# Reordered attention prologue: two load queues, q projected from raw xT, exponentials ahead of the weight splits

### What does this kernel compute?

```python
def attention(x, wq, wk, wv, wo, bo):              # x = layernorm(input), 16 heads of 8
    q, k, v = heads(x @ wq.T), heads(x @ wk.T), heads(x @ wv.T)
    qf, kf = elu(q) + 1.0, elu(k) + 1.0
    denom = sum(qf * sum(kf over tokens)) + 1e-6
    kv = einsum('bhsd,bhse->bhde', kf, v)
    out = einsum('bhsd,bhde->bhse', qf, kv) / denom
    return merge_heads(out) @ wo.T + bo

x = x + attention(layernorm(x), ...)               # x: 4 x 1024 x 128
x = x + moe(layernorm(x), ...)                     # 8 experts, top 2, hidden 256, exact gelu
```

### What does the change do?

Loads are issued from two queues: the second half of the tokens, the key weights and the second half of xT move to ScalarE's. The bias column comes by a load of its own. Key and query weights are centered into one bank and copied once. q is projected from raw xT; rstd is spread over partitions by four transposes of a broadcast column, copied to SBUF by ScalarE, and multiplied into q on VectorE. The exponential of the first half of the keys works on Relu(-k). On ScalarE all exponentials now stand ahead of the first weight split, and the copies of the reciprocals' columns come there from VectorE. Key features of two pairs are summed by TensorE instead of by GpSimd. The reciprocals are spread by transposes in place of matmuls with the identity.

```diff
@@ -135,8 +133,8 @@
         bank = [ctx.enter_context(nc.psum_tensor(f"bank{i}", [P, HW], F32)) for i in range(8)]
         wo_sb = smalls_sb[:, SMALLS:SMALLS + D]
 
-        wkc_ps, wqc_ps, wvoc_ps = bank[0][:, 0:D], bank[5][:, 0:D], bank[7][:, D:3 * D]
-        xsT_ps, q_ps = [bank[3], bank[6]], bank[4]
+        w_kq_ps, wvoc_ps = bank[0][:, 0:2 * D], bank[7][:, D:3 * D]
+        rstd_ps, q_ps = bank[3], bank[4]
         k_ps = [bank[1], bank[2]]
         knT_ps, kvT_ps, w_ps = bank[5][:, 0:D], bank[5][:, D:2 * D], bank[5][:, 2 * D:4 * D]
         ksum_ps = bank[6][:, 0:1]
...
@@ -239,12 +237,11 @@
         def _(sp):
             half = OWN * D
             sp.dma_start(x_sb[:, 0:OWN, :].rearrange("p j d -> p (j d)"), x_tok[:, 0:half]).then_inc(s["x_own_in"], 16)
-            sp.dma_start(wk_sb[:, :], wkT).then_inc(s["wk_in"], 16)
+            sp.dma_start(w_attn_sb[:, 0:D], w_attn[:, 0:D]).then_inc(s["wq_in"], 16)
             sp.dma_start(xT_sb[:, 0:HW], xT[:, 0:HW]).then_inc(s["xT_own_in"], 16)
-            sp.dma_start(x_sb[:, OWN:TILES, :].rearrange("p j d -> p (j d)"), x_tok[:, half:2 * half]).then_inc(s["x_other_in"], 16)
-            sp.dma_start(xT_sb[:, HW:2 * HW], xT[:, HW:2 * HW]).then_inc(s["xT_other_in"], 16)
-            sp.dma_start(w_attn_sb[:, :], w_attn).then_inc(s["w_attn_in"], 16)
+            sp.dma_start(w_attn_sb[:, D:3 * D], w_attn[:, D:3 * D]).then_inc(s["w_attn_in"], 16)
             sp.dma_start(smalls_sb[:, :], smalls).then_inc(s["small_in"], 16)
+            sp.dma_start(wk_sb[:, D:D + 1], wkT[:, D:D + 1], allow_slow_non_contiguous=True).then_inc(s["bo_in"], 16)
             sp.dma_start(w1_sb[:, :], w1T).then_inc(s["w1_in"], 16)
             sp.dma_start(w2_sb[:, :], w2T).then_inc(s["w2_in"], 16)
 
@@ -301,17 +298,19 @@
                 pool.wait_ge(s["var_done"], h + 1)
                 g.tensor_tensor(rstd1[:, t], var_eps[:, t], minus_half[:, :], ALU.pow).then_inc(s["rstd1_done"], 1)
 
-            pool.wait_ge(s["rstd1_done"], 2)
-            g.tensor_tensor(xs[:, OWN:TILES, :], x_sb[:, OWN:TILES, :],
-                            rstd1[:, OWN:TILES].unsqueeze(2).broadcast_to([P, OWN, D]), ALU.mult).then_inc(s["xs_other"], 1)
+            def scaled_tokens(h):
+                t = slice(h * OWN, (h + 1) * OWN)
+                pool.wait_ge(s["rstd1_done"], h + 1)
+                g.tensor_tensor(xs[:, t, :], x_sb[:, t, :], rstd1[:, t].unsqueeze(2).broadcast_to([P, OWN, D]), ALU.mult)\
+                    .then_inc(s["xs_done"], 1)
+
+            scaled_tokens(0)
+            pool.wait_ge(s["k_done"], 2)
+            g.tensor_scalar(k_pos[:, :, :], k_sb[:, OWN:TILES, :], 0.0, None, ALU.max).then_inc(s["k_pos_done"], 1)
+            scaled_tokens(1)
 
             pool.wait_ge(s["kf_done"], 1)
             g.tensor_tensor(kf_pairs[:, 0:2, :], kf[:, 0:2, :], kf[:, 2:4, :], ALU.add).then_inc(s["kf_own_pairs"], 1)
-            pool.wait_ge(s["kf_own_pairs"], 1)
-            g.tensor_tensor(kf_own[:, :], kf_pairs[:, 0, :], kf_pairs[:, 1, :], ALU.add).then_inc(s["kf_own_done"], 1)
-            pool.wait_ge(s["kf_other_pairs"], 1)
-            g.tensor_tensor(kf_other[:, :], kf_pairs[:, 2, :], kf_pairs[:, 3, :], ALU.add).then_inc(s["kf_other_done"], 1)
-
 
             for whole, hi, lo, hi_done, lo_done in ((w1_sb, w1_hi, w1_lo, w1_hi_done, "w1_lo_done"),
                                                     (w2_sb, w2_hi, w2_lo, w2_hi_done, "w2_lo_done")):
@@ -351,47 +350,52 @@
                 act.wait_ge(s["w2_in"], 16)
                 A.activation(w2_hi[:, part(n)], w2_sb[:, part(n)], ACT.Copy).then_inc(w2_hi_done[n], 1)
 
-            act.wait_ge(s["wkc_ps_done"], 1)
-            A.activation(wkc[:, :], wkc_ps, ACT.Copy).then_inc(s["wkc_done"], 1)
+            half = OWN * D
+            act.dma_start(x_sb[:, OWN:TILES, :].rearrange("p j d -> p (j d)"), x_tok[:, half:2 * half]).then_inc(s["x_other_in"], 16)
+            act.dma_start(wk_sb[:, 0:D], wkT[:, 0:D]).then_inc(s["wk_in"], 16)
+            act.dma_start(xT_sb[:, HW:2 * HW], xT[:, HW:2 * HW]).then_inc(s["xT_other_in"], 16)
+
+            act.wait_ge(s["w_kq_ps_done"], 1)
+            A.activation(w_kq[:, :], w_kq_ps, ACT.Copy).then_inc(s["w_kq_done"], 1)
+
+            act.wait_ge(s["rstd_ps_done"], 1)
+            A.activation(rstd_rows[:, :], rstd_ps[:, :], ACT.Copy).then_inc(s["rstd_rows_done"], 1)
+            act.wait_ge(s["k_done"], 1)
+            A.activation(exp_k[:, 0:OWN, :], k_sb[:, 0:OWN, :], ACT.Relu, scale=-1.0).then_inc(s["neg_k_done"], 1)
+            act.wait_ge(s["neg_k_done"], 1)
+            A.activation(exp_k[:, 0:OWN, :], exp_k[:, 0:OWN, :], ACT.Exp, scale=-1.0).then_inc(s["exp_k_done"], 1)
+            act.wait_ge(s["k_done"], 2)
+            A.activation(exp_k[:, OWN:TILES, :], k_sb[:, OWN:TILES, :], ACT.Exp).then_inc(s["exp_k_done"], 1)
+            act.wait_ge(s["q_done"], 1)
+            A.activation(exp_q[:, :], q_sb[:, :], ACT.Exp).then_inc(s["exp_q_done"], 1)
 
             act.wait_ge(s["xT_own_in"], 16)
+            act.wait_ge(s["bo_in"], 16)
             A.activation(x_boT[:, :], xT_sb[:, 0:HW], ACT.Identity, bias=wk_sb[:, D:D + 1]).then_inc(s["x_boT_done"], 1)
-
-            act.wait_ge(s["rstd1_done"], 1)
-            for j in halves[0]:
-                last = A.activation(xs[:, j, :], x_sb[:, j, :], ACT.Copy, scale=rstd1[:, j:j + 1])
-            last.then_inc(s["xs_own"], 1)
-
-            def exp_keys(h):
-                t = slice(h * OWN, (h + 1) * OWN)
-                act.wait_ge(s["k_done"], h + 1)
-                A.activation(exp_k[:, t, :], k_sb[:, t, :], ACT.Exp).then_inc(s["exp_k_done"], 1)
-
-            exp_keys(0)
-
-            for h in range(2):
-                act.wait_ge(s["xsT_ps_done"], h + 1)
-                A.activation(xsT[:, cols(2 * h, 2)], xsT_ps[h][:, PAIR], ACT.Copy).then_inc(s["xsT_done"], 1)
-            act.wait_ge(s["wqc_ps_done"], 1)
-            A.activation(wqc[:, :], wqc_ps, ACT.Copy).then_inc(s["wqc_done"], 1)
-            exp_keys(1)
-            w1_upper(0)
-            act.wait_ge(s["q_ps_done"], 1)
-            A.activation(exp_q[:, :], q_ps[:, :], ACT.Exp).then_inc(s["exp_q_done"], 1)
 
             act.wait_ge(s["wvoc_ps_done"], 1)
             A.activation(wvoc[:, :], wvoc_ps, ACT.Copy).then_inc(s["wvoc_done"], 1)
 
             A.activation(unused[:, :], ln_eps[:, :], ACT.Sqrt)
+            w1_upper(0)
             act.wait_ge(s["knT_ps_done"], TILES)
             A.activation(knT[:, :], knT_ps, ACT.Copy).then_inc(s["knT_done"], 1)
             w1_upper(2)
-            w1_upper(3)
+
+            def reciprocal_columns(h):
+                heads = slice(h * OWN // 2 * NH, (h + 1) * OWN // 2 * NH)
+                act.wait_ge(s["rden_done"], h + 1)
+                A.activation(rden_rows[:, cols(2 * h, 2)].rearrange("p (n e) -> p n e", e=DH),
+                             rden[:, heads].unsqueeze(2).broadcast_to([P, OWN // 2 * NH, DH]), ACT.Copy).then_inc(s["rden_rows_done"], 1)
+
+            reciprocal_columns(0)
+            reciprocal_columns(1)
             def output_weights(n, done):
                 act.wait_ge(s["w_ps_done"], done)
                 A.activation(w_both[:, cols(n)], w_ps[:, cols(n)], ACT.Copy).then_inc(s["w_done"], 1)
 
             output_weights(1, 1)
+            w1_upper(3)
             w2_upper(0)
             w2_upper(1)
             output_weights(0, 2)
@@ -466,29 +470,29 @@
                 V.tensor_tensor(k_sb[:, t, :], k_ps[h][:, :].rearrange("p (j d) -> p j d", d=D),
                                 rstd1[:, t].unsqueeze(2).broadcast_to([P, OWN, D]), ALU.mult).then_inc(s["k_done"], 1)
 
-            def key_above_zero(h):
-                dve.wait_ge(s["k_done"], h + 1)
-                V.tensor_scalar(k_pos[:, half_tiles[h], :], k_sb[:, half_tiles[h], :], 0.0, None, ALU.max).then_inc(s["k_pos_done"], 1)
-
             def key_features(h):
+
                 t = half_tiles[h]
                 dve.wait_ge(s["exp_k_done"], h + 1)
-                dve.wait_ge(s["k_pos_done"], h + 1)
-                V.scalar_tensor_tensor(kf[:, t, :], exp_k[:, t, :], 1.0, k_pos[:, t, :], ALU.min, ALU.add)\
-                    .then_inc(s["kf_done"], 1)
+                if h == 0:
+                    V.scalar_tensor_tensor(kf[:, t, :], k_sb[:, t, :], 0.0, exp_k[:, t, :], ALU.max, ALU.add).then_inc(s["kf_done"], 1)
+                else:
+                    dve.wait_ge(s["k_pos_done"], 1)
+                    V.scalar_tensor_tensor(kf[:, t, :], exp_k[:, t, :], 1.0, k_pos[:, :, :], ALU.min, ALU.add).then_inc(s["kf_done"], 1)
 
             scale_keys(0)
-            key_above_zero(0)
             scale_keys(1)
+            dve.wait_ge(s["rstd_rows_done"], 1)
+            dve.wait_ge(s["q_ps_done"], 1)
+            V.tensor_tensor(q_sb[:, :], q_ps[:, :], rstd_rows[:, :], ALU.mult).then_inc(s["q_done"], 1)
             key_features(0)
-            key_above_zero(1)
             key_features(1)
             dve.wait_ge(s["kf_done"], 2)
```

(86 more changed lines are left out.)

### Where does the old version spend its time?

How to read it: one execution, slowest core, us unless ns; L and a number is a source line. 1 busy time by engine, 2 the same in 40 slices (tenths; PEclk the granted TensorE clock), 3 DMA queues, 4 the chain that set the end, 5 groups by cost and what they waited for, 6 DMA issues and landing times.

```text
span 57.9 us, 809 instructions; the slowest of 8 cores (55.6 to 58.6 us)
## 1 busy us (share of the span) xinstructions
PE 46.0 (79%) x239; PEld 39.3 (68%) x239; DVE 42.6 (74%) x105; ACT 30.5 (53%) x59; POOL 35.6 (61%) x53
## 2 busy tenths in 40 slices
PE   3948856999997679996999999999999997833000
PEld 3926836998878569945998787888888884632000
DVE  0053097197298973568969799999999999999930
ACT  4401844085698062349939999999995910000000
POOL 5854208528833999900970837979978069954810
PEclk9999999999999965699999999999999999999955
DMA  0568999999000000000000004799796300000013
GB/s 0 180 184 218 246 271 311 323 345 294 40 0 0 6 11 0 0 0 0 0 0 0 0 11 127 218 308 194 130 146 204 127 0 0 0 0 0 6 67 114
DMA packets 2788, 5.91 MB, mean 102 GB/s; under 512 B 320, under 2 KB 992, under 8 KB 2528
## 3 DMA queue, kind: packets, MB, share of 16 engines
q1 hardware_dynamic: 2784, 5.87, 36.9%
HBM read 5.59 MB, written 0.28 MB: 101 GB/s over the span
## 4 chain that ended last, share of the span: by engine, by line
PE 26%; POOL 16%; DVE 16%; ACT 13%; DMA 11%; issue 9%; SPq 3%; DVEq 0%; POOLq 0%; ACTq 0%
POOL hidden_lo L233 16%; DMA xT_sb<-xT 11%; ACT hidden L424 8%; PE bank L713 4%; DVE rden_rows L517 3%; ACT hidden_hi L344 3%; DVE weighted_y L639 3%; DVE hidden_hi L583 3%; DVE acc L656 2%; PE bank L783 2%; PE bank L771 2%; PE bank L735 2%; DVE exp_q L489 2%; PE bank L740 2%; PE bank L818 2%
## 5 line engine op out<-in xcount | busy, mean ns | idle before, releaser
L233 POOL TENSOR_TENSOR hidden_lo<-hidden,hidden_hi 128x512 fp32r<-128x512 f32 x10 | 15.3, 1551 | 6.2 <-DVE hidden_hi L583 4.2
L320 POOL TENSOR_TENSOR w_lo<-w_sb,w_hi 128x512 fp32r<-128x512 f32 x8 | 10.1, 1283 | 4.8 <-ACT w_hi L352 2.9
L424 ACT ACTIVATE hidden<-bank,smalls_sb 128x512 f32<-128x512 f32 x16 | 10.3, 684 | 1.8 <-PE bank L822 1.8
L818 PE MATMUL bank<-xn_hi,w_hi 128*128 128x512 f32 (+1 forms) x20 | 7.3, 364 | 0.6 <-ACT xn_hi L413 0.6
L857 PE MATMUL bank<-hidden_lo,w_hi 128*128 128x512 f32 (+1 forms) x20 | 5.9, 362 | 1.5 <-POOL hidden_lo L233 1.3
L819 PE MATMUL bank<-xn_hi,w_lo 128*128 128x512 f32 (+1 forms) x20 | 7.0, 348 | 0.0
L854 PE MATMUL bank<-hidden_hi,w_lo 128*128 128x512 f32 (+1 forms) x20 | 6.8, 347 | 0.0
L822 PE MATMUL bank<-xn_lo,w_hi 128*128 128x512 f32 (+1 forms) x20 | 6.7, 345 | 0.0
L853 PE MATMUL bank<-hidden_hi,w_hi 128*128 128x512 f32 (+1 forms) x20 | 6.7, 345 | 0.0
L344 ACT ACTIVATE hidden_hi<-hidden 128x512 fp32r<-128x512 f32 x10 | 6.1, 629 | 0.2
L639 DVE SCALAR_TENSOR_TENSOR weighted_y<-bank,smalls_sb,combine_all 128x512 f32<-128x512 f32 (+1 forms) x10 | 6.2, 632 | 0.0
(11 more groups left out here) (132 smaller groups left out, 96.3 us busy)
## 6 DMA issues: line engine op xcount, KB each, us to landing
combine_all<-combine_dram SPq DMA_DIRECT2D x8, 256.0 KB, 6.0
w_sb<-w1T SPq DMA_DIRECT2D x1, 1024.0 KB, 9.1
w_sb<-w2T SPq DMA_DIRECT2D x1, 1024.0 KB, 11.3
x_sb<-x_tok SPq DMA_DIRECT2D x2, 256.0 KB, 3.9
xT_sb<-xT SPq DMA_DIRECT2D x2, 256.0 KB, 5.3
out<-acc SPq DMA_DIRECT2D x2, 128.0 KB, 1.8
w_attn_sb<-w_attn SPq DMA_DIRECT2D x1, 192.0 KB, 6.4
smalls_sb<-smalls SPq DMA_DIRECT2D x1, 80.0 KB, 6.1
```

Of the source, the lines that this page charges most:

```text
L233: engine.tensor_tensor(hidden_lo[:, i % SPLITS, c, :], hidden[:, i % DEPTH, c, :], hidden_hi[:, i % SPLITS, c, :].bitcast(F32), ALU.subtract)\
L320: g.tensor_tensor(lo[:, part(n)], whole[:, part(n)], hi[:, part(n)].bitcast(F32), ALU.subtract)\
L424: A.activation(hidden[:, i % DEPTH, c, :], h_ps[h_set(i)][c][:, :], ACT.Gelu, bias=smalls_sb[:, k:k + 1])\
L818: T.matmul(dst, w1_hi[:, chunk(i, c)], xn2_hi[:, t], start=True, stop=False)
```

### How fast was the old version?

| | us |
|---|---|
| time, median (2 runs) | 61.19 |
| time of the profiled execution | 60.48 |
| its span, core 7 / core 6 (page) | 58.6 / 57.9 |
| spans of the eight cores | 55.6 to 58.6 |
| PE busy, page | 46.0 (79%) |
| DVE busy | 42.6 (74%) |
| POOL busy | 35.6 (61%) |
| ACT busy | 30.5 (53%) |
| granted clock of core 7, 12 to 15 / 15 to 18 / 18 to 21 / 21 to 24 / 24 to 27 us | 1.00 / 0.82 / 0.50 / 0.54 / 1.00 |

### What did the forecast say?

The prediction took the attention part, a serial chain over five engines up to the denominators, as what changes; 1.5 + 0.6 + 0.2 = 2.3 us, so 61.2 to 58.9 us, range 57.5 to 60.3 us.

### Did it help?

The edit cost 3.8% of the run time.

The changed kernel takes 63.52 us (median of 11 runs, 62.49 to 64.53), the kernel before beside it 61.1 us (10 runs). The ratio is 1.038, with a 95% interval of 1.031 to 1.045: slower. Ratios leave out runs in which one die was disturbed; medians don't, so the two can differ by one or two per cent.

A forecast was written before the change was run, and what follows sets the result against it.

The forecast's parts named there:

- an earlier start of the denominators: Attention part: the denominators were to start near 16.5 us, 1.5 us earlier.
- the move of loads to a second queue: Token loads: two queues bring both halves side by side, first statistics later and second earlier, counted as zero.
- a wait ahead of q's exponential: ScalarE: q's exponential stands behind a weight split awaiting w1; putting the split behind all exponentials removes a 2.2 us wait.
- the later splits absorbed: Expert part: GpSimd idles 1.96 us before its first hidden split, so later weight splits cost nothing.
- strongest way to the other side: Shared bandwidth delays the first token half by 1.8 us and experts starve: about 62.6 us; chance of slower 0.05.
- starved experts: Expert part, in the case for a slower kernel: the later weight splits leave the experts waiting; no size of its own.
- The exponential of q: Attention chain: exp_q near 13.2 us instead of 15.29, after about 0.7 us of new scaling on VectorE.
- The transposes: Behind the denominators: spreading reciprocals costs 0.60 us for four instead of 1.06 us, twice on the chain, about 0.6 us together.
- a better clock: Whole kernel: 0.2 us gained from a better clock while the chain is denser.
- The expert part: After attention: it should shift as a whole, with GpSimd's 1.96 us of idle time taking up the later weight splits.

### Why was the prediction wrong?

It forecast 58.9 us by an earlier start of the denominators (the sums that divide the attention output); they start 2.7 us later, and the kernel takes 63.5 us against 61.1. Its main steps failed: it counted the move of loads to a second queue as zero, it took a wait ahead of q's exponential on one core for a wait of the kernel, and it let the denominators follow that exponential by 3.3 us where 5.4 us pass.

**The main cause: the loads.** The prediction counted the second load queue as zero: "the first statistics come later and the second earlier". It looked only at the tokens. The keys need xT, and xT's own half landed at 6.4 us before (issued at 1.7, 4.7 us to landing, slowest core) and lands at 8.4 us now (6.7 us). The other half of xT, wanted later, is now in flight beside it, and the second half of the tokens is now ahead of it; which of them weighs more was not tried. The two halves of xT land within 0.2 us of each other, 0.5 us ahead of where the later one landed before. The own keys start at 8.8 instead of 6.8 us, and what follows up to the denominators comes later with them: with the loads back on one queue in the old order, the changed kernel starts the denominators 2.05 us earlier, at 18.2 us. In time, that kernel is 1.3 us above the kernel before by the medians (61.5 against 60.2 us); the changed kernel is 2.4 and 3.1 us above it on two other chips. The Trainium skill, "DMA: Bandwidth & Descriptors", section "Issuing engines are not separate DMA queues", says that DMAs from different engines run on the same 16 DMA engines and interleave, and that only issue time is saved; the landing times of this trace, 6.7 and 6.9 us for the halves of xT, agree with it. The prediction had named this as its strongest way to the other side, with 62.6 us, and gave it too little: the chance of slower was 0.05. It also lumped it with starved experts, which did not happen.

**The second cause: VectorE behind GpSimd.** The prediction moved the first weight split out of the way of q's exponential and called the later splits absorbed. It did not ask what the moved split would meet. ScalarE's upper part now ends just ahead of ksum_heads, the sum of key features laid out by heads; GpSimd's lower part starts, and ksum_heads, 0.23 us of work, takes 1.24 us ahead of the denominators on all eight cores, on the slowest ending 0.04 us behind the split. With GpSimd's splits held until ksum_heads is done, it takes 0.23 us and the denominators start 0.9 us earlier. The experts gain less: the wait then falls on VectorE ahead of the reciprocals, which start 1.48 us behind the denominators instead of 0.63 to 1.05 us, and the time (61.8 us against 60.2 for the kernel before, ratio 1.040) does not show the repair. The Trainium skill, "SBUF — State Buffer", section "Who interferes with whom", says that VectorE and GpSimd share a port pair and that, where both need it, the one that issues first keeps it for its whole instruction. The traces agree: the wait ends with the split, and moves to the next instruction when the split is moved (a 128x8 subtraction of two SBUF tiles then takes 1.26 us instead of 0.17). For an instruction with one SBUF input, as ksum_heads is, the section ties this to VectorE's 2-port modes; in which mode it ran no run here shows.

Both together: with one queue and the splits held the kernel takes 60.4 us against 62.9 for the changed kernel on the same chip, 2.6 of the 3.1 us that it was above the kernel before there (59.9). How the 2.6 us divide was not measured.

**The exponential of q, the core of the forecast.** The prediction took 1.5 us from a 2.2 us wait between a ready q and its exponential, which it read from the slowest core. Over the cores of that trace this wait is 2.16, 0.88 and 0.52 us on three and 0.03 to 0.05 us on five. On the second slowest, core 6, the exponential starts as soon as TensorE has projected q:

```profile
13.85 1.17 PE L740 MATMUL bank<-xsT,wqc 128*128 128x512 f32 x2
...
15.05 0.60 ACT L380 ACTIVATE exp_q<-bank 128x512 f32<-128x512 f32 x1 [1.20 <-PE bank L740]
```

So taking the split out of the way frees one core by 2.2 us and most by nothing. In the kernel before with only the exponential put ahead of the split, the latest core starts its denominators at 18.1 us as before (18.0), ksum_heads meets the split (0.79 us on seven cores), and the time is 1.4% above the kernel before (interval 0.3 to 2.5%).

The exponential was to start near 13.2 us, with the denominators 3.3 us behind it. It starts at 14.8 us, and at 12.7 us with the loads on one queue. That this is near the forecast is luck: it comes earlier because TensorE projects q 2.0 us earlier (10.8 instead of 12.8 us), not because a wait is gone. The 3.3 us are 5.4 us. The clamp of exp_q stands on VectorE behind the features of both halves of the keys and a pair sum, so the exponential, finished, waits 2.4 us, until 17.8 us. In the kernel before the features were done while q was still awaited. The late keys are not the reason, since with the loads on one queue it still waits 2.2 to 2.4 us; the early q and its scaling ahead of the first feature have turned the order around. Beside them GpSimd runs k_pos (the positive part of the second half's keys), the scaled tokens and the pair sums, and the second feature takes 1.46 us on most cores. With k_pos back on VectorE, on top of the one queue and the held splits, the clamp starts 0.6 and the denominators 0.5 us earlier, and the time is level with the kernel before (ratio 1.002, 0.991 to 1.013).

**The transposes** were right in kind: the spread of the reciprocals over each pair of tiles takes 0.43 us of the chain instead of 0.85, in both kernels at the 1.2 GHz level on the slowest core. They were to bring 0.6 us and brought 0.85 on that chain. The forecast was near by luck: it set 0.60 us for four transposes against 1.06 us for four tiles by matmul, but the 1.06 us are two tiles, at the 1.2 GHz level, and the 0.60 us were run at 2.4 GHz; the same four transposes take 1.02 to 1.06 us on five other cores. Still, from the start of the denominators to the first expert matmul it is 8.9 us in both kernels on their slowest cores. Some of the gain goes to the clock.

**The clock.** The 0.2 us for "a better clock" had no row behind them and did not come. These are windows of core 7 before (columns: from:to, length, busy of PE, PEld, DVE, ACT, POOL, granted clock, DMA share, GB/s):

```profile
16.00:17.00 1.00, 0.00 (x0) 0.00 (x0) 1.00 (x1) 0.98 (x2) 0.72 (x1) 0.96 0.08 33
17.00:18.00 1.00, 0.02 (x1) 0.05 (x1) 0.93 (x5) 0.99 (x4) 0.00 (x0) 0.50 0.00 0
...
23.00:24.00 1.00, 1.00 (x8) 1.00 (x7) 0.52 (x2) 0.51 (x1) 0.93 (x1) 0.63 0.06 16
```

and of core 5 after:

```profile
20.00:21.00 1.00, 0.38 (x4) 0.41 (x4) 0.97 (x4) 0.47 (x1) 0.44 (x1) 0.95 0.00 0
21.00:22.00 1.00, 1.00 (x6) 1.00 (x7) 0.45 (x2) 0.21 (x1) 0.83 (x1) 0.50 0.06 16
...
26.00:27.00 1.00, 1.00 (x7) 1.00 (x6) 0.40 (x3) 0.48 (x2) 1.00 (x2) 0.50 0.00 0
27.00:28.00 1.00, 1.00 (x6) 0.94 (x6) 0.41 (x3) 0.04 (x1) 1.00 (x2) 0.63 0.00 0
```

Both have some 6.8 us at the 1.2 GHz level there. Before, the first microsecond of it falls on an idle TensorE (busy 0.02 in 17 to 18 us); after, the whole of it falls on the busy stretch behind the denominators. Cores at the same clock tell what the change gained. From the denominators to the first expert matmul, cores that kept the full clock took 7.5 us in the kernel before (two cores) and 6.2 us in the changed one (one core in a second trace of it, two with the loads on one queue); with 3.4 us at the 1.2 GHz level it is 8.1 to 9.1 against 7.4 to 7.6 us, with 6.8 us 8.9 and 9.4 against 8.6 to 9.0 us. So the stretch is up to 1.3 us shorter at the same clock, and gains least on the cores that set the time. There, where both kernels have 6.8 us, the place of these 6.8 us would take the gain back; this is argued from the rows above and was not tried alone. In the kernel before two cores of eight had 6.8 us and two none; in the changed kernel four had 6.8 us and none kept the full clock (two and one in the second trace). Why a core loses the clock there was not tried.

**The expert part** shifts as a whole, as forecast: 31.7 us from its first matmul to the end before, 31.5 after, and GpSimd idles 1.96 us ahead of its first hidden split in both.

### What carries over to other kernels?

A second load queue brought little here (the last half of xT landed at 8.6 instead of 9.1 us) and delayed the load that was wanted first by 2 us. So put what is wanted first ahead in one queue, and check every consumer of every load before calling a new order neutral. Before a wait is priced, read it on every core: the one on which this forecast rested was 2.2 us on one core and nothing on five. When a long GpSimd instruction is moved, look at which VectorE instructions it now stands beside; here a tiny one on the critical chain then took as long as what was left of the long one. When work is put earlier on one engine, follow its result to the next engine's queue: it gains only if that queue has come so far.

### What did the runs show of the hardware?

VectorE's ksum_heads (128x16, one SBUF input, the scalar from PSUM) is held until a GpSimd subtraction ends: 1.24 instead of 0.23 us. GpSimd's split takes 1.44 to 1.68 us where it starts while VectorE still writes qfT, and 1.27 us where it starts behind it; that VectorE's instruction is what lengthens it was not tried. GpSimd needs 1.49 us for a maximum of 128x512 float32 against zero, VectorE 0.42 us. In every trace of this study the time that a core spends at the 1.2 GHz level in the later attention part is near 0, 3.4 or 6.8 us, and it differs between the cores of one execution; in six of the nine traces the slowest core is one with 6.8 us.
